# First attention scores moved inside the last value projection, two loads held back, affine columns first, fewer filling matmuls

### What does this kernel compute?

```python
x_filtered = ifft(fft(x_quat, axis=1) * spectral_gate, axis=1).real
x = x + hamilton(q_left_n, hamilton(x_filtered, q_right_conj))      # a rotation of channels

def norm(x, t, gw, gb, bw, bb):
    return (t @ gw.T + gb) * x * rsqrt(mean(x * x) + 1e-6) + (t @ bw.T + bb)

y = norm(x, cond, ...1)                       # 16 heads of 16 channels
q, k, v = y @ Wq.T, y @ Wk.T, y @ Wv.T
x = x + softmax(q @ k.T / 4) @ v @ Wo.T
y = norm(x, cond, ...2)                       # hidden width 1024
return x + (silu(y @ gate_w.T) * (y @ hid_w.T)) @ out_w.T
```

### Which lines change?

The affine columns are computed ahead of the first scaling on VectorE, and the order of some preparation work on VectorE, ScalarE and TensorE is changed. The SyncE queue waits for the second half of `x` before it issues the loads of the stacking matrices, the value weights, the output weights and `spread`. The first scores are issued in the middle of the last value projection. The second scores no longer come after the wait for the last value bank. The matmuls of no use are fewer, and two groups of them are gone (`BUSY_LEAD`, `BUSY_CLOSE`). The second tile's steps in the feed-forward come one piece earlier.

```diff
-WARM_TURNS = (6, 6, 0, 0)
+WARM_TURNS = (2, 0, 0, 0)
-BUSY_STEP, BUSY_TURN, BUSY_LEAD, BUSY_GROUP, BUSY_LAST_START, BUSY_LAST_GROUP, BUSY_CLOSE = 3, 5, 3, 6, 2, 5, 5
+BUSY_STEP, BUSY_TURN, BUSY_GROUP, BUSY_LAST_START, BUSY_LAST_GROUP = 1, 4, 4, 2, 5
...
-        prep = [("L0", 0), ("L0", 1), ("L0", 2), ("T", 0), ("T", 1), ("L0", 3), ("Q",), ...
+        prep = [("L0", 0), ("L0", 1), ("L0", 2), ("T", 0), ("L0", 3), ("T", 1), ("Q",), ...
...
             sp.dma_start(x_t[1][:, :, :], ...).then_inc(x_loaded[1], 16)
+            sp.wait_ge(x_loaded[1], 16)
+            sp.dma_start(stacks_raw[:, :, :], to_stack).then_inc(stacks_loaded, 16)
             sp.dma_start(w_raw[:, 2], wt[:, 2]).then_inc(w_loaded[2], 16)
-            sp.dma_start(stacks_raw[:, :, :], to_stack).then_inc(stacks_loaded, 16)
...
+            act.dma_start(cond_bc[:, :], cond.partition_broadcast(P)).then_inc(cond_loaded, 16)
             act.dma_start(gw[:, :, :], gwt).then_inc(cond_loaded, 16)
-            act.dma_start(cond_bc[:, :], cond.partition_broadcast(P)).then_inc(cond_loaded, 16)
...
             for p in range(2):
                 norm_affine(p)
-            for p in range(2, PARTS):
-                square_tokens(p)
+                square_tokens(2 + p)
...
-            for n in range(1, 5):
+            for n in range(1, 4):
                 gate(n)
                 high_hidden(n)
             square_own(1)
...
             high_weights(0)
+            dve.wait_ge(cond_loaded, 16 * 2)
+            ... gprod, gb and gb_ready, as they stood after scale_tokens(0)
             high_weights(1)
             scale_tokens(0)
-            ... gprod, gb and gb_ready
...
             scale_tokens(1)
-            high_weights(2)
-            (both scalings of the stacks)
             for p in range(2):
                 for kt in range(KT):
                     high_tokens(p, kt)
                     low_tokens(p, kt)
+                if p == 0:
+                    scale_stacks(0)
+            scale_stacks(1)
+            high_weights(2)
...
                 hidden(n)
-                if n == 4:
+                if n == 3:
                     add_attention(1)
-                elif n == 6:
+                elif n == 5:
                     scale_own(1)
+                low_hidden(n)
+                if n == 5:
                     affine_own(1)
-                low_hidden(n)
...
-                        busy(dst, BUSY_LEAD if g == 1 else 0)
                         pe.wait_ge(k_loaded[g], 16 * K_MOVES)
...
+            def fill_middle(step, inside):
+                fill_first(inside)
+                if step == prep[-1]:
+                    for bank in range(RING, RING + SCORES):
+                        wait_evacuated(pe, *last_user[bank])
+                    scores(0)
...
-                if s - 2 not in TURNS:
+                if s and s - 2 not in TURNS:
                     scores(s)
...
-                if s == 0:
-                    wait_evacuated(pe, *last_user[7])
-                elif s in TURNS:
+                if s in TURNS:
                     values(s)
-                elif s < FULL:
+                elif 0 < s < FULL:
+                    if s == 1:
+                        wait_evacuated(pe, *last_user[7])
...
             project(1, 1)
-            pe.wait_ge(probs_ready, 2 * (STEPS - 1))
-            busy(score_bank(2 * (STEPS - 2)), BUSY_CLOSE)
             turn_own(0)
...
             feed(3)
+            project_last(1)
             give(1)
-            project_last(1)
```

More of the change, by code:

```diff
@@ L125, in build @@
         scr_q = nc.dram_tensor("scr_q", (D, COPIES, OWN), f32, kind="Internal").ap()
-        prep = [("L0", 0), ("L0", 1), ("L0", 2), ("T", 0), ("T", 1), ("L0", 3), ("Q",), ("K", 0, 0), ("stack_q", 0),
+        prep = [("L0", 0), ("L0", 1), ("L0", 2), ("T", 0), ("L0", 3), ("T", 1), ("Q",), ("K", 0, 0), ("stack_q", 0),
                 ("T", 2), ("stack_k", 0, 0), ("T", 3), ("stack_q", 1), ("V", 0), ("stack_k", 0, 1), ("K", 1, 0),
@@ L703, in _ @@
             square_own(1)
-            for n in range(5, PIECES - 1):
+            for n in range(4, PIECES - 1):
                 gate(n)
@@ L765, in _ @@
             high_weights(0)
+            dve.wait_ge(cond_loaded, 16 * 2)
+            link(nc.vector.tensor_tensor(gprod[:, :, :], gw[:, :, :],
+                                         cond_bc[:, :].unsqueeze(1).to_broadcast([P, 8, DT]), ALU.mult))
+            link(nc.vector.reduce_sum(gb[:, :], gprod[:, :, :], AX.X))
+            nc.vector.tensor_tensor(gb[:, :], gb[:, :], qc[:, 7:15], ALU.add).then_inc(gb_ready, 1)
             high_weights(1)
@@ L776, in _ @@
             scale_tokens(0)
[L777 to L781, removed]
             def high_tokens(p, kt):
@@ L801, in k_low, with scale_stacks @@
                                         ALU.subtract).then_inc(free_sem("K", c, 0), 1)
-            scale_tokens(1)
-            high_weights(2)
-            dve.wait_ge(stacks_loaded, 16)
-            for i in range(GP):
+            def scale_stacks(i):
+                dve.wait_ge(stacks_loaded, 16)
                 nc.vector.tensor_scalar(stacks[:, i], stacks_raw[:, :, :], qc[:, PAIR_COL + i:PAIR_COL + i + 1], None,
                                         ALU.mult).then_inc(stacks_ready, 1)
+            scale_tokens(1)
             for p in range(2):
@@ L1188, in fill_first @@
                     fill_ring(next(firsts))
+            last_user = {plan[step][1]: step for step in prep}
+            def fill_middle(step, inside):
[4 more added lines that the diff above has]
+                    scores(0)
             for step in prep:
                 inside, after = mixed.get(step, (0, 0))
-                prepare(step, lambda: fill_first(inside))
+                prepare(step, lambda: fill_middle(step, inside))
                 fill_first(after)
@@ L1196, in _ @@
                 fill_ring(item)
-            last_user = {plan[step][1]: step for step in prep}
-            for bank in range(RING, RING + SCORES):
-                wait_evacuated(pe, *last_user[bank])
             for s in range(CLOSING + 1):
```

### What did one profiled run look like?

The page is one execution under the profiler, slowest core; times in us unless marked ns, Lnnn a source line. Parts: engine busy times, 40 slices in busy tenths (PEclk is TensorE's granted clock), DMA queues, the critical chain, the costliest instruction groups (busy, mean ns, idle before and its releaser), DMA issues.

```text
span 123.9 us, 2744 instructions; the slowest of 8 cores (122.4 to 123.9 us)
## 1 busy us (share of the span) xinstructions
PE 115.0 (93%) x1018; PEld 84.2 (68%) x1018; DVE 76.5 (62%) x168; ACT 69.7 (56%) x162; POOL 44.9 (36%) x55
## 2 busy tenths in 40 slices
PE   4979979899999979999999999999999999699991
PEld 4968867764658755546554555458787899699990
DVE  0473997886679685997988798820042265554541
ACT  3106188761551355888677776886996443624430
POOL 7233707283133850010023999698522100210000
PEclk9999999999999999999999999999999999999999
DMA  2949200726466566689920000000000000000101
GB/s 70 302 155 402 68 13 5 257 77 114 86 108 106 89 106 107 106 189 418 373 103 5 0 0 0 5 0 3 5 3 0 0 5 0 0 0 5 42 3 42
DMA packets 4677, 10.45 MB, mean 84 GB/s; under 512 B 1160, under 2 KB 2912, under 8 KB 4536
## 3 DMA queue, kind: packets, MB, share of 16 engines
q1 hardware_dynamic: 4088, 9.32, 28.4%
q10 hardware_dynamic: 576, 0.95, 2.1%
HBM read 6.74 MB, written 1.05 MB: 63 GB/s over the span
## 4 chain that ended last, share of the span: by engine, by line
PE 71%; DVE 16%; ACT 5%; DMA 3%; issue 2%; POOL 1%; ACTq 0%; DVEq 0%
PE psum L954 17%; PE psum L1240 11%; PE psum L1112 9%; PE psum L1127 8%; PE psum L1070 8%; DVE half_max L824 6%; PE psum L1145 4%; PE psum L965 3%; DMA qc<-in_coef 3%; DVE xs L772 2%; PE psum L1077 2%; PE psum L991 2%; PE psum L1085 1%; ACT prob L682 1%; PE psum L1090 1%
## 5 line engine op out<-in xcount | busy, mean ns | idle before, releaser
L824 DVE TENSOR_REDUCE half_max<-psum 128x1 f32<-128x512 f32 x64 | 40.7, 686 | 7.9 <-PE psum L1070 7.4
L682 ACT ACTIVATE prob<-psum 128x512 f32<-128x512 f32 x64 | 34.2, 598 | 11.0 <-PE psum L1112 10.6
L1112 PEld LDWEIGHTS psum<-q_st,k_st 50*128 50x128 f32 x160 | 11.1, 185 | 10.8 <-ACT prob L682 7.4
L1112 PE MATMUL psum<-q_st,k_st 50*128 50x256 f32 (+1 forms) x160 | 16.6, 308 | 0.7 <-ACT v_sb L590 0.7
L1240 PE MATMUL psum<-yn,f_rows 128*128 128x128 f32 x128 | 17.0, 276 | 0.0
L1070 PE MATMUL psum<-k_st,q_st 50*128 50x512 f32 x64 | 15.9, 445 | 0.2 <-ACT k_st L599 0.2
L1240 PEld LDWEIGHTS psum<-yn,f_rows 128*128 128x128 f32 x128 | 15.7, 191 | 0.2 <-issue 0.2
L1127 PE MATMUL psum<-prob,v_sb 128*32 128x256 f32 x192 | 15.3, 391 | 0.2 <-ACT prob L682 0.2
L433 POOL TENSOR_TENSOR inv_rms<-ms_eps,neg_half 128x2 f32<-128x2 f32 (+1 forms) x6 | 4.3, 719 | 20.6 <-ACT ms_eps L551 20.6
L1070 PEld LDWEIGHTS psum<-k_st,q_st 50*128 50x128 f32 x64 | 7.2, 184 | 3.9 <-issue 2.9
L960 PE MATMUL psum<-ident 128*128 128x128 f32 x47 | 7.9, 334 | 1.6 <-POOL ident L414 1.6
(11 more groups left out here) (133 smaller groups left out, 214.3 us busy)
## 6 DMA issues: line engine op xcount, KB each, us to landing
f_rows<-in_ft SPq DMA_DIRECT2D x1, 3072.0 KB, 11.4
k_st<-k_hi SPq DMA_DIRECT2D x24, 64.0 KB, 2.3
w_raw<-in_wt SPq DMA_DIRECT2D x3, 256.0 KB, 7.2
k_st<-k_lo SPq DMA_DIRECT2D x12, 64.0 KB, 2.3
q_st<-scr_q SPq DMA_DIRECT2D x2, 288.0 KB, 4.6
x_t<-in_xt ACTq DMA_DIRECT2D x1, 512.0 KB, 4.9
x_t<-in_xt SPq DMA_DIRECT2D x1, 512.0 KB, 8.6
wo_raw<-in_wot SPq DMA_DIRECT2D x1, 512.0 KB, 9.3
```

The costliest lines, as they stand in the source:

```text
L682: nc.scalar.activation(prob[:, unit % PROBS, :], score_bank(unit), ACT.Exp, scale=DH ** -0.5).then_inc(probs_ready, 1)
L824: nc.vector.tensor_reduce(out=half_max[:, g % 2, u // 2, u % 2, half:half + 1], in_=ring_bank(item), axis=AX.X, op=ALU.max).then_inc(ring_ ...
L1112: last = nc.tensor.matmul(score_bank(unit)[:, n * width:(n + 1) * width], k_st[half_rows(e), p, kt * P:(kt + 1) * P], q_st[half_rows(e), p ...
```

### How long did it take before?

| what | value |
|---|---|
| median of 3 runs | 126.72 us |
| the profiled execution's own time | 125.75 us |
| its span, slowest core | 123.9 us |
| TensorE busy | 115.0 us (93%) |
| VectorE busy | 76.5 us (62%) |
| ScalarE busy | 69.7 us (56%) |
| GpSimd busy | 44.9 us (36%) |
| granted TensorE clock, mean of each core | 0.996 to 1.000 |
| share of the chain that ended last: TensorE, VectorE, ScalarE | 71%, 16%, 5% |

### What happened to the run time?

Change in run time: -3.6%.

| | before | after |
|---|---|---|
| median, 4 runs each | 126.23 us (125.71 to 138.69) | 121.59 us (121.38 to 133.77) |
| span of the slowest core, profiled execution | 123.9 us | 119.8 us |
| TensorE busy | 115.0 us | 111.6 us |
| VectorE busy | 76.5 us | 75.5 us |

The ratio of after to before is 0.964, with a 95% interval of 0.957 to 0.971: the change is faster by 3.6%. Each kernel had one execution far above the others, which the ratio leaves out (138.69 us, and 133.77 us with a mean clock of 0.826 on cores 4 and 5, of which no trace was kept).

The account below looks back on a forecast made before the run. The prediction took TensorE's chain of waits at full clock as the bound. Gains of 1.2 + 0.4 + 1.1 + 0.5 + 0.6 + 1.4 = 5.2 us off 126.7 gave 121.5, raised to 122.0 for VectorE's maxima; range 120.0 to 124.8.

Parts of the forecast that it names:

- That TensorE carries the chain wherever the diff acts: In all four places the diff touches, TensorE carries the chain of waits, so work removed or a wait closed there shortens the time.
- 0.5 at the group boundaries: At the later attention group boundaries: two fillings fewer at each, counted as 0.5 us in all.
- 0.6 in the closing: In the closing: the five fillings before the first turn (0.60 us) fall away, counted as 0.6 us.
- The 0.5 us that the forecast allowed for the maxima: Within the groups: VectorE's maxima stand on the chain and may take some gain back, so 122.0 us instead of 121.5.
- First scores inside the last value projection, 1.1 us: Transition: exponentials run under TensorE's work and the second scores no longer wait for the last value eviction, 1.1 us.
- The second tile a piece earlier, 1.4 us: Closing: scaled rows come a piece earlier and the 1.76 us ScalarE and VectorE stretch mostly closes, 1.4 us.
- The preparation, "they fit there in part ... I count 1.2 us": Preparation: the affine columns (2.41 us) partly fit VectorE's 1.89 us idle before the first scaling; gain 1.2 us, not 2.4.
- The fillings of the preparation, 0.4 us: Before the second group's first maxima: three fillings (0.36 us) are gone, counted as 0.4 us.
- The other side, a fall of the clock to 127 us: TensorE's clock falls after a short idle; preparation or maxima eat the gain: 127 us; chance 0.05 slower by over 2%.

### Why was the prediction right in total, and where a step missed?

The time forecast was 122.0 us, in a range of 120.0 to 124.8; measured were 121.59 us, against 126.23 before, a ratio of 0.964.

**The main cause.** The change gains on TensorE's own chain, in four places that hardly touch: between fixed events on TensorE, the medians over the cores fell by 1.12 us in the preparation, 1.38 at the first attention steps, 1.04 up to the closing and 1.20 between the two tiles' turns. By kind, the moves alone, with every matmul of no use kept, took 125.67 us down to 124.33; with the fillings reduced as well it is 121.6. So the moves bring 1.3 us (the first scores 0.92 and the second tile 1.22 of the stretches, less 0.52 by which the preparation grows with all its fillings), and the fillings 2.7 us on top of them. The fillings' part can't be had whole without the moves: the fillings reduced alone, in the old order, gave 128.93 us against 126.57.

**That TensorE carries the chain wherever the diff acts: right in the attention and the closing.** Every stretch became shorter, the last by 0.06 us, and nothing was given back later. VectorE's maxima rose from 6% to 11% of the chain without taking back anything: the stretch up to the closing fell by 1.04 us, where 1.1 had been counted (0.5 at the group boundaries, 0.6 in the closing). The 0.5 us that the forecast allowed for the maxima was not taken. In the preparation the chain runs over VectorE and, on the slowest core, over a load.

**First scores inside the last value projection, 1.1 us: right, a little low.** The stretch fell by 1.38 us. Put back alone, the scores lengthen it by 0.92; the other 0.46 is that of the fewer fillings at the first steps, which the sum did not count there.

**The second tile a piece earlier, 1.4 us: right, a little high.** The stretch fell by 1.20 us; with these steps a piece later again the kernel took 123.12 us, and TensorE again waited 1.01 us for the scaled rows.

**The preparation, "they fit there in part ... I count 1.2 us": this step was mis-sized.** The new orders shorten the stretch by 0.56 us on a core where the loads land in time, and not at all in the time of the slowest core: with the old orders and the fewer fillings the kernel took 121.61 us, the same as with the new. Where the loads land in time the columns do fit ahead of the first scaling, and TensorE starts its first projection 1.93 us sooner. That VectorE is nearly full from then on was right, but it takes back more than was counted: the chain then runs over VectorE for 4 us, and the next part of the tokens comes only 0.61 us sooner.

On the slowest core of the profiled execution the preparation took 34.29 us, 1.5 more than on the others and more than the 33.90 of the slowest core before. The chain there begins with the load of the second half of the tokens, which came at 12.33 us. The two loads that the columns need came late as well, the later one 10.0 us after its issue, so that the columns pushed the first scaling to 13.54 us. Rotation and scaling were both done at about 14.4 us, so this trace does not tell which of the two alone would have held the core. Landings were no worse than before: on one core of the kernel before the later of the columns' loads took 10.1 us, and the rotation of the second half began at 12.94 us, but the old order lost only 0.3 us by it, as there the columns keep the second scaling until about 15 us on the other cores too. Two more traces of kernels with the new orders have a core held in the same way (rotation of the second half at 12.54 and 13.34 us, stretches of 34.28 and 34.84). Whether holding back the other loads does good or harm by itself was not tried; the median landing of the second half of the tokens hardly moved.

**The fillings of the preparation, 0.4 us: low.** The forecast counted three of them, and the ten warming transposes at nothing. With the old orders, fewer fillings and warmings shorten the preparation by 0.54 us, since TensorE waits there for VectorE; with the new orders, putting them all back costs 1.64 us, and 0.83 of it stands already at the first projection, behind the warming transposes. Orders and fillings together gave 1.12 us where 1.2 + 0.4 had been counted. That the gain forecast, 4.7 us after the 0.5 allowed for the maxima, came so near the 4.64 measured is in part luck: the allowance that was not needed stood in for the 0.48 us missing here.

**The other side, a fall of the clock to 127 us: its mechanism is real, and the changed kernel just avoids it.** The granted clock was 0.996 or more on every core in its three executions near 121.5 us. With the first scores behind the last value projection again, TensorE waited 1.19 us for an eviction. In all four executions one to four cores had a mean clock of 0.88 to 0.97, and on the one that was traced the clock fell to the 1.2 GHz level right behind this wait, for over 12 us; the median was 131.61 us. With three fillings again instead of one behind each of the four ring fillings at this place the wait was 0.73 us, the clock held in all four executions, and the kernel took 123.39 us. What the move of the first scores brings is therefore not its 0.92 us alone: it is the condition for leaving out these eight fillings. The other fillings could go without it, as the 123.39 us show. The Trainium skill, page "TensorE: Matmul & The Clock Gate", section "Part 1: The HAM clock gate", says that TensorE's clock is gated by a monitor of how busy it has lately been, with half the rate as the idle state. The traces agree on the two levels, 0.50 and 1.00, and on the fall behind a wait; the way back they show less simply, as TensorE was busy for 12 us without a break and stayed at 0.50.

### What carries over to other kernels?

Matmuls of no use can be insurance for the clock at one particular wait: close that wait first by a move of real work, and only then take its filling away, as neither half shows what the pair is worth. When a kernel's fillings are thinned, look at the granted clock of every core in several executions, since one of five kept a full clock where the other four did not. In an order that makes early work wait for a load, count the latest landing over the cores, not that of one core: the time is that of the slowest, and a shorter chain can lay bare a load that the longer one had hidden.

### What did the runs show of the hardware that was not expected?

- On three traced cores, in two kernels, the granted clock fell from 1.00 to 0.50 right behind a wait of TensorE of 1.19 us; in the same executions other cores kept 1.00 with the same wait. Where eight fillings had made the wait 0.73 us, all cores kept 0.996 or more in four executions. What sets the cores apart was not found.
- Once fallen, the clock of one core stayed at 0.50 while TensorE was busy without a break for 12 us, from 46 to 58 us, and came back before 62 us. Such a fall cost a core 5.8 us (53.30 us instead of 47.5 in the stretch up to the closing); a shorter one cost 2.9 us (50.41).
- The same load landed at quite different times from core to core: the second half of the tokens 8.1 to 10.2 us after its issue in one execution of the changed kernel, 7.8 to 10.8 us in one of the kernel before.
- The start of the first rotation varied by core between 6.5 and 7.9 us before and 7.2 and 8.2 after; such differences, beside the work, decide which core is the slowest by a few tenths of a microsecond.
